# Two-layer graph attention on one core: second-layer gathers of the stream in passes of one slot for eight tiles

## The chip, the core and the metric

The kernel runs on one core of a Trainium2 chip. The metric is the device time of one execution in microseconds (us). One core has TensorE (PE) for matmuls, VectorE (DVE), ScalarE (ACT) and GpSimd (POOL), 16 DMA engines, and SyncE (SP), which here only issues transfers. Each engine works through its own queue in order; semaphores tie the queues together. POOL issues all indirect DMAs ("gathers"): one gather fetches up to 128 rows of a table in HBM, one for each partition, by a column of indices.

## What is computed

Two layers of graph attention over 8192 nodes with 128 features, one head in the first layer and four in the second. The graph is an 8192 x 8192 int32 adjacency matrix with the diagonal set and about four other neighbours in a row.

```python
h = jnp.maximum(_layernorm(x), 0.0)
x = x + _L0_gnn_ref(h, adj, w0, w0_a1, w0_a2)   # e = leaky_relu(f_1 + f_2.T), softmax over adj > 0, times h @ w0
h = jnp.maximum(_layernorm(x), 0.0)
x = x + _L1_gnn_ref(h, adj, W, a)               # the same with 4 heads of 32 features
```

For a node that is: take the table row (features times weight, and the score terms) of each neighbour, form the scores, and add up the rows weighted by their softmax.

## The kernel before

Rows are tiled by 128 partitions: 64 tiles, two to a pair, 32 pairs. The matrix comes in by the pair, eight transfers of 1 MB through a ring of four slots (SP, L423). PE folds each slot (L1010), DVE finds the neighbours in the folded codes and writes a list of up to 16 keys a row, sorted by index; three keys a row are fetched directly (`DIRECT`), the rest of all rows of a tile are packed into two blocks of 128 places (`BLOCKS`), so a tile costs five gathers (`GATHERS`) in each layer. The first layer of a pair runs four steps behind its listing (`LAG`): its ten gathers (`gather_first`, L520), its attention, the sum on PE (`sum_rows`), the layer norm, the projection to a row of the second table, and the store of that row to HBM. This is the **stream**, 31 steps; POOL does `gather_first(g - 3)` in step g.

The second layer of a tile can fetch a neighbour once that neighbour's row of the second table is stored. The kernel starts before all are there. From step `FIRST_EARLY` = 19 on, one **pass** a step gathers for four tiles the first one or two slots (`gather_early`, L539) from the part of the table that exists (`seen_pairs`, the step minus 5, in pairs); a key beyond that part leaves its slot empty and goes to a later one (`early_keys`, L1541). In the next step the class `Early` on DVE turns the fetched rows into a running softmax: scores (L1393 to L1425), their total (L1431), the weighting of the rows (L1437) and of the tile's own row (L1442), and the adding up (L1448). Two buffers hold a pass's rows, so a pass waits until the one two before it is summed, and for the stored tables. Three more passes with three slots for the last twelve tiles are spread between the last first-layer gathers, into the ring's memory.

After the stream comes the **tail**. POOL does what is left of each pair with `gather_late` (L553): 2 x (5 - slots already fetched) gathers, 8, 6 or 4 for a pair. The order is `by_rows`: pairs of 6, then of 4, then of 8. DVE takes a pair when its rows have landed (L1211), PE sends scores and probabilities to packed places and back (L923, L933) and sums (L949 to L958). Six buffers hold late rows. A flag on the lists sends the kernel to a dense form if a tile has more than 256 packed rows.

Of the kernel before, what the change touches and what calls it, by code (L numbers as in the profile page):

```python
# [5 lines left out]
P = 128  # L6
D = 128
HEADS = (1, 4)
MAXH = max(HEADS)
F_DST = D  # L10
# [25 lines left out]
FIRST_EARLY = 19  # L36
# [13 lines left out]
AX = mybir.AxisListType.X  # L50

# [16 lines left out]
def build(nc, x, adj, w0, w0_a1, w0_a2, w1, a1h, out):  # L68
# [7 lines left out]
    assert x.shape[1] == D and NQ > 4 and NQ % 2 == 0 and NG % 2 == 0 and FIRST_EARLY > 2 * LAG  # L76
# [19 lines left out]
    assert all(2 * j + 1 < seen_pairs(j) for j in range(STREAM_EARLY))  # L96
    assert all(early_slots(j) < DIRECT for j in range(STREAM_EARLY)) and 0 < STREAM_EARLY < EARLY
    assert all(early_slots(j) <= early_slots(j + 1) <= DIRECT for j in range(EARLY - 1))
# [7 lines left out]
    with ExitStack() as ctx:  # L106
# [32 lines left out]
        most_early = max(early_slots(j) for j in range(STREAM_EARLY))  # L139
        early_w = QUAD * most_early * GROW  # L140
# [4 lines left out]
        tail_at = (EARLY - STREAM_EARLY) * last_w  # L145
# [3 lines left out]
        def early_rows(j):  # L149
            k = early_slots(j)  # L150
            if j < STREAM_EARLY:
                rows = early_buf[:, j % EARLY_BUFS, 0:QUAD * k * GROW]
            else:
                rows = ring_f[:, (j - STREAM_EARLY) * last_w:(j - STREAM_EARLY) * last_w + QUAD * k * GROW]
            return rows.rearrange("p (k t c) -> p k t c", k=k, t=QUAD)

        def tail_rows(a):
            b, k = late_at[a] % TAIL_BUFS, DIRECT - early_slots(a // 2)
# [56 lines left out]
        early = sb("early", [P, 2, FOUND])  # L215
        more = sb("more", [P, 2, FOUND])
        rest_key = sb("rest_key", [P, 2, CANDS])
        early_score = sb("early_score", [P, 1 + DIRECT, QUAD, MAXH])
        last_score = code_rest[:, 5 * NT:5 * NT + (EARLY - STREAM_EARLY) * (1 + DIRECT) * QUAD * MAXH]            .rearrange("p (j w) -> p j w", j=EARLY - STREAM_EARLY)
# [109 lines left out]
        last_landed = [sem(f"last_landed{b}") for b in range(EARLY - STREAM_EARLY)]  # L329
# [28 lines left out]
        def first_slot(layer, a):  # L358
            return early_slots(a // 2) if layer else 0

        def early_scores(j):
            k = 1 + early_slots(j)
            if j < STREAM_EARLY:
                return early_score[:, 0:k, :, :]
            return last_score[:, j - STREAM_EARLY, 0:k * QUAD * MAXH].rearrange("p (k t h) -> p k t h", k=k, t=QUAD)
# [40 lines left out]
        def _(sp):  # L406
# [28 lines left out]
            with sp.If(dense > 0):  # L435
                for j in range(STREAM_EARLY, EARLY):
                    sp.wait_ge(last_landed[j - STREAM_EARLY], 16 * QUAD * early_slots(j))
# [27 lines left out]
        def _(pool):  # L465
# [59 lines left out]
            def gather_early(j, tiles):  # L525

                seen = seen_pairs(j)
                if j < STREAM_EARLY:
# [1544 lines left out]
```

## Time and profile before

| | us |
|---|---|
| median of three runs | 1184.61 |
| lowest and highest | 1182.70, 1184.97 |
| the profiled execution | 1187.0 |
| its span | 1185.3 |
| busy in the span: PE, DVE, ACT, POOL | 861.6, 696.5, 593.6, 653.0 |

All times of the trace are microseconds from the start of the span. A group of the page gives busy time and the mean of one instruction, then the engine's idle time before them and what ended it. In the timelines the bracket is the engine's idle time before the instruction and what released it; "issue" is time in which it waited for nothing that the profile shows. The granted clock of TensorE is given as a share of 2.4 GHz. The matrix is in by about 780 us.

### The profile page before, as it was taken

How to read it: one execution, taken by the hardware profiler on the slowest of the kernel's cores; microseconds unless marked ns; L12 is line 12 of the kernel's file. 1: busy time of each engine (PE TensorE's matmuls, PEld its weight loads, DVE VectorE, ACT ScalarE, POOL GpSimd, SP SyncE). 2: the span in 40 equal slices, each digit the busy share in tenths (PEclk: the TensorE clock that was granted, in tenths of full speed). 3: DMA queues.
4: the chain of work that ended last, by engine and by line, in shares of the span. 5: the costliest groups of instructions: out<-in, count | busy, mean ns of one | idle time of the engine just before them, and what ended most of it. 6: DMA issues, size and time to landing. Idle time of an engine off the chain costs nothing.

```text
span 1185.3 us, 17682 instructions
## 1 busy us (share of the span) xinstructions
PE 861.6 (73%) x4448; PEld 631.4 (53%) x4448; DVE 696.5 (59%) x3393; ACT 593.6 (50%) x1748; POOL 653.0 (55%) x663
## 2 busy tenths in 40 slices
PE   0786688887878777778878687765551878887776
PEld 0552254555545555445555455445551777777776
DVE  7134547645755764666577766775535666675454
ACT  2861456676676677666666666665332222221110
POOL 1000444354355344455656777777776777777772
PEclk9977677888898889877787868765665777787667
DMA  8799999999999999999999999941122333333231
GB/s 288 296 350 394 412 399 406 394 408 378 405 408 387 405 387 408 389 397 388 394 379 404 396 384 380 393 148 44 40 52 52 66 72 70 72 76 67 65 66 36
DMA packets 86433, 324.57 MB, mean 274 GB/s; under 512 B 16897, under 2 KB 41814, under 8 KB 53568
## 3 DMA queue, kind: packets, MB, share of 16 engines
q1 hardware_dynamic: 49328, 277.65, 59.4%
q0 software_dynamic: 20544, 37.84, 12.5%
q10 hardware_dynamic: 16464, 7.98, 2.7%
q8 instruction: 37, 0.61, 0.2%
q14 instruction: 60, 0.49, 0.1%
HBM read 316.02 MB, written 12.85 MB: 277 GB/s over the span
## 4 chain that ended last, share of the span: by engine, by line
DMA 33%; PE 25%; POOL 16%; issue 10%; ACT 9%; DVE 6%; DVEq 0%; SPq 0%; ACTq 0%; POOLq 0%
DMA ring<-adj 30%; PE ps_code L1010 10%; POOL shared L553 6%; POOL ring L553 6%; PE ps_sum L953 3%; PE ps_sum L958 3%; POOL shared L520 2%; ACT shared L706 2%; POOL ring L539 1%; PE ps_sum L955 1%; PE ps_sum L949 1%; ACT turned_dist L762 1%; PE ps_move L933 1%; PE ps_h L913 1%; PE ps_h L977 1%
## 5 line engine op out<-in xcount | busy, mean ns | idle before, releaser
L520 POOL DMA_INDIRECT shared<-table,idx_all x320 | 319.8, 999 | 389.3 <-DVE idx_all L1645 298.8
L1010 PE MATMUL ps_code<-ring,fold_w 128*128 128x512 fp8e5 x1024 | 347.2, 472 | 109.4 <-DMA ring<-adj 108.8
L1010 PEld LDWEIGHTS ps_code<-ring,fold_w 128*128 128x128 fp8e5 x1024 | 103.6, 114 | 252.8 <-issue 210.4
L553 POOL DMA_INDIRECT shared<-table,idx_all x108 | 109.1, 1010 | 37.4 <-issue 36.5
L1590 DVE COPY keys<-ps_h 128x2 f32<-128x2 f32 x32 | 5.1, 160 | 199.8 <-PE ps_h L969 199.8
L539 POOL DMA_INDIRECT early_buf<-table,idx_all x80 | 90.1, 1126 | 40.5 <-issue 23.5
L553 POOL DMA_INDIRECT ring<-table,idx_all x96 | 93.3, 972 | 29.3 <-issue 28.3
L683 ACT ACTIVATE pick<-shared 128x1024 f32<-128x1024 uint8 x64 | 67.1, 1048 | 70.4 <-PE ps_sum L958 70.4
L953 PE MATMUL ps_sum<-shared,ident 128*128 128x128 f32 x464 | 90.2, 339 | 11.9 <-DVE own L1360 11.7
L691 ACT ACTIVATE score<-score 128x34 f32<-128x34 f32 (+3 forms) x64 | 17.2, 269 | 162.0 <-DVE score L1271 161.7
L669 ACT ACTIVATE code_sb<-ps_code 128x512 f32<-128x512 f32 x64 | 38.1, 595 | 109.2 <-PE ps_code L1010 109.2
L958 PE MATMUL ps_sum<-shared,pick 128*128 128x128 f32 x392 | 75.8, 327 | 19.2 <-ACT shared L716 19.1
L953 PEld LDWEIGHTS ps_sum<-shared,ident 128*128 128x128 f32 x464 | 80.3, 250 | 15.4 <-DVE own L1360 15.3
L933 PEld LDWEIGHTS ps_move<-prob,pick 128*128 128x128 f32 x512 | 75.5, 220 | 24.4 <-DVE prob L1305 19.0
L933 PE MATMUL ps_move<-prob,pick 128*128 128x13 f32 (+1 forms) x512 | 72.6, 281 | 17.2 <-DVE prob L1305 17.2
L958 PEld LDWEIGHTS ps_sum<-shared,pick 128*128 128x128 f32 x392 | 66.0, 238 | 22.4 <-ACT shared L716 22.4
L923 PE MATMUL ps_turn<-back,pick 128*128 128x52 f32 x256 | 40.7, 310 | 46.2 <-DVE back L1211 44.4
L1137 DVE MAX8 code<-code_sb 128x8 f32<-128x512 f32 x64 | 43.9, 686 | 50.6 <-ACT code_sb L669 50.6
L949 PE MATMUL ps_sum<-x_sb,ident 128*128 128x128 f32 x256 | 68.4, 360 | 0.0
L955 PE MATMUL ps_sum<-own,ident 128*128 128x128 f32 x256 | 64.8, 345 | 3.3 <-DVE own L1360 3.3
L613 ACT ACTIVATE h_sb<-x_sb,shift,rstd 128x128 f32<-128x128 f32 x64 | 28.1, 486 | 76.7 <-DVE shift L1677 76.7
L977 PEld LDWEIGHTS ps_h<-keys,pick_map 128*128 128x128 f32 x256 | 41.1, 242 | 41.7 <-DVE pick_map L1605 41.0
(212 smaller groups left out, 1978.7 us busy)
## 6 DMA issues: line engine op xcount, KB each, us to landing
ring<-adj SPq DMA_DIRECT2D x256, 1024.0 KB, 9.3
shared<-table,idx_all POOLq DMA_INDIRECT x428, 2.7
table<-tab ACTq DMA_DIRECT2D x16, 264.0 KB, 17.0
out<-x_sb SPq DMA_DIRECT2D x32, 128.0 KB
table<-tab ACTq DMA_DIRECT2D x27, 132.0 KB, 10.0
ring<-table,idx_all POOLq DMA_INDIRECT x132, 2.6
early_buf<-table,idx_all POOLq DMA_INDIRECT x80, 5.6
table<-tab SPq DMA_DIRECT2D x5, 132.0 KB, 2.2
```

The lines of the kernel that those rows point to most:

```text
L520: nc.gpsimd.indirect_dma_start(to, None, tables[0][0:N, :], bass.IndirectOffsetOnAxis(ap=idx_all[:, 2 * m + s, k:k + 1], axis=0), bounds_c ...
L539: nc.gpsimd.indirect_dma_start(early_rows(j)[:, k, t, :], None, tables[1][0:seen * 2 * P, :], bass.IndirectOffsetOnAxis(ap=idx_all[:, QUAD ...
L553: nc.gpsimd.indirect_dma_start(to, None, tables[1], bass.IndirectOffsetOnAxis(ap=idx_all[:, 2 * a + s, k:k + 1], axis=0))\
L683: nc.scalar.activation(pick[b][:, :, :, :, :].rearrange("p s w k q -> p s (w k q)"), pick8[:, both(g), :, :, :].rearrange("p s w k q -> p ...
L933: done = nc.tensor.matmul(ps_prob[:, BLOCKS * s + k, 0:heads, :], pick[b % 2][:, s, 0, k, :], prob[:, s, 0:heads, 1 + DIRECT:], start=True ...
L949: nc.tensor.matmul(to[:, s, :], ident[:, :], x_sb[:, bass.ds(2 * a + s, 1), :], start=True, stop=False)
L953: nc.tensor.matmul(to[:, s, :], ident[:, :], direct[:, s, k, 0:D], start=False, stop=False)
L955: nc.tensor.matmul(to[:, s, :], ident[:, :], own[:, s, :], start=False, stop=False)
L958: done = nc.tensor.matmul(to[:, s, :], pick[u % 2][:, s, 1, k, :], blocks[:, BLOCKS * s + k, 0:D], start=False, stop=(k == BLOCKS - 1))
L977: done = nc.tensor.matmul(ps_info[:, BLOCKS * s + k, :], pick_map[:, s, k * P:(k + 1) * P], keys[:, s, DIRECT:], start=True, stop=True)
L1010: done = nc.tensor.matmul(ps_code[:, s, :], fold_w[:, fold, :], ring8[:, slot, k, :, 0], start=(fold == 0), stop=(fold == FOLDS - 1))
L1137: nc.vector.max(code[:, b % 2, s, 0:FOUND], code_sb[:, 2 * (b % 2) + s, :]).then_inc(first_codes, 1)
```

## The change

The rule for the passes (`FIRST_EARLY`, `seen_pairs`, `early_slots`) gives way to a table, `STREAM_PASSES`: step, first tile, number of tiles, first slot, number of slots. There are twelve passes in the stream, in steps 16, 17, 19, 22 and 24 to 31, each of eight gathers. Nine take one slot of eight tiles, three take two slots of four tiles. Tiles 8 to 39 are visited twice: the first pass fetches slot 0, a later one, which sees more of the table, slot 1. That second pass scales the running total and the tile's running sum by the change of the row maximum and adds its own slot. If a row's first neighbour was beyond the first pass, the second pass takes it (`second_keys`). Tiles 0 to 7 get one slot, 8 to 51 two, 52 to 63 three, as the last twelve did. The core of the diff (renames of the index and shapes of eight tiles are left out):

```diff
+Pass = namedtuple("Pass", "step first tiles slot slots")
+OCT = 2 * QUAD
+STREAM_PASSES = [Pass(16, 0, OCT, 0, 1), Pass(17, OCT, OCT, 0, 1), Pass(19, 2 * OCT, OCT, 0, 1),
+                 Pass(22, 3 * OCT, OCT, 0, 1), Pass(24, 3 * OCT, OCT, 1, 1), Pass(25, 4 * OCT, OCT, 0, 1),
+                 Pass(26, 2 * OCT, OCT, 1, 1), Pass(27, 10 * QUAD, QUAD, 0, 2), Pass(28, OCT, OCT, 1, 1),
+                 Pass(29, 11 * QUAD, QUAD, 0, 2), Pass(30, 4 * OCT, OCT, 1, 1), Pass(31, 12 * QUAD, QUAD, 0, 2)]
...
-    EARLY = NG // 2
-    STREAM_EARLY = NG - FIRST_EARLY
-
-    def seen_pairs(j):
-        return min(FIRST_EARLY + j, NG) - TABLE_LAG
-
-    def early_slots(j):
-        return 1 + (8 * seen_pairs(j) >= 5 * NG) + (32 * seen_pairs(j) >= 27 * NG)
+    assert x.shape[1] == D and NQ > 4 and NQ % 2 == 0 and NG % 2 == 0 and STREAM_PASSES[0].step > 2 * LAG
+    stream = len(STREAM_PASSES)
+    passes = STREAM_PASSES + [Pass(NG, tile, QUAD, 0, DIRECT) for tile in range(13 * QUAD, NT, QUAD)]
+    at_step = {p.step: e for e, p in enumerate(STREAM_PASSES)}
+    def seen_pairs(e):
+        return passes[e].step - TABLE_LAG
+    def passes_of(a):
+        return [e for e, p in enumerate(passes) if p.first <= 2 * a < p.first + p.tiles]
+    def early_slots(a):
+        return sum(passes[e].slots for e in passes_of(a))
 
     def late_rows(a):
-        return 2 * (GATHERS - early_slots(a // 2))
+        return 2 * (GATHERS - early_slots(a))
...
-            def gather_early(j, tiles):
-
-                seen = seen_pairs(j)
-                if j < STREAM_EARLY:
-                    landed = early_landed[j % EARLY_BUFS]
-                    if j >= EARLY_BUFS:
-                        pool.wait_ge(early_summed, j - EARLY_BUFS + 1)
+            def gather_early(e, tiles):
+                p, seen = passes[e], seen_pairs(e)
+                if e < stream:
+                    landed = early_landed[e % EARLY_BUFS]
+                    if e >= EARLY_BUFS:
+                        pool.wait_ge(early_summed, e - EARLY_BUFS + 1)
                 else:
-                    landed = last_landed[j - STREAM_EARLY]
+                    landed = last_landed[e - stream]
                     pool.wait_ge(adj_folded, 2 * QUARTERS * NG)
-                for g in range(seen_pairs(j - 1) if j else 0, seen):
+                for g in range(seen_pairs(e - 1) if e else 0, seen):
                     pool.wait_ge(table1_stored[g], 16)
                 for t in tiles:
-                    for k in range(early_slots(j)):
+                    for k in range(p.slots):
                         nc.gpsimd.indirect_dma_start(
-                            early_rows(j)[:, k, t, :], None, tables[1][0:seen * 2 * P, :],
-                            bass.IndirectOffsetOnAxis(ap=idx_all[:, QUAD * j + t, k:k + 1], axis=0),
+                            early_rows(e)[:, k, t, :], None, tables[1][0:seen * 2 * P, :],
+                            bass.IndirectOffsetOnAxis(ap=idx_all[:, p.first + t, p.slot + k:p.slot + k + 1], axis=0),
                             bounds_check=seen * 2 * P - 1, oob_is_err=False).then_inc(landed, 16)
...
             for m in range(NG - LAG + 1):
                 gather_first(m)
-                j = m + LAG - 1 - FIRST_EARLY
-                if j >= 0:
-                    gather_early(j, range(QUAD))
-            last = [(j, t) for j in range(STREAM_EARLY, EARLY) for t in range(0, QUAD, 2)]
+                if m + LAG - 1 in at_step:
+                    e = at_step[m + LAG - 1]
+                    gather_early(e, range(passes[e].tiles))
...
                 def add_own(self):
-                    nc.vector.tensor_tensor(self.score[:, 0, :, :], tab[:, self.tiles, F_DST:F_DST + MAXH],
-                                            tab[:, self.tiles, F_SRC:F_SRC + MAXH], ALU.add).then_inc(vec_done, 1)
+                    own_dst = tab[:, self.tiles, F_DST:F_DST + MAXH]
+                    if self.p.slot == 0:
+                        done = nc.vector.tensor_tensor(self.score[:, 0, :, :], own_dst,
+                                                       tab[:, self.tiles, F_SRC:F_SRC + MAXH], ALU.add)
+                    else:
+                        done = nc.vector.tensor_copy(self.score[:, 0, :, :], own_dst)
+                    done.then_inc(vec_done, 1)
                     self.after = steps.inc()
...
                 def row_total(self):
-                    dve.wait_ge(early_exps_ready, self.j + 1)
-                    nc.vector.tensor_reduce(early_total[:, self.tiles, :], self.score.rearrange("p k t h -> p t h k"),
-                                            AX, ALU.add)
+                    dve.wait_ge(early_exps_ready, self.e + 1)
+                    so_far = early_total[:, self.tiles, :]
+                    if self.p.slot == 0:
+                        nc.vector.tensor_reduce(so_far, self.score.rearrange("p k t h -> p t h k"), AX, ALU.add)
+                        return
+                    nc.vector.tensor_tensor(so_far, so_far, self.score[:, 0, :, :], ALU.mult).then_inc(vec_done, 1)
+                    dve.wait_ge(vec_done, steps.inc())
+                    for k in range(self.d):
+                        nc.vector.tensor_tensor(so_far, so_far, self.score[:, 1 + k, :, :], ALU.add)
...
                 def early_keys(self):
 
                     dve.wait_ge(vec_done, self.after)
-                    beyond = float(N - seen_pairs(self.l // 2) * 2 * P)
+                    beyond = [float(N - seen_pairs(e) * 2 * P) for e in passes_of(self.l)]
+                    d = passes[passes_of(self.l)[0]].slots
                     for to in (keys, early):
-                        done = nc.vector.scalar_tensor_tensor(to[:, :, 0:self.d], first[:, :, 0:self.d], beyond,
-                                                              first[:, :, 0:self.d], ALU.is_gt, ALU.mult)
+                        done = nc.vector.scalar_tensor_tensor(to[:, :, 0:d], first[:, :, 0:d], beyond[0],
+                                                              first[:, :, 0:d], ALU.is_gt, ALU.mult)
+                    if len(beyond) > 1:
+                        done = nc.vector.scalar_tensor_tensor(second[:, :, :], first[:, :, 0:1], beyond[0],
+                                                              first[:, :, 0:1], ALU.is_le, ALU.mult)
+                    done.then_inc(vec_done, 1)
+                    self.after = steps.inc()
+                def second_keys(self):
+                    if len(passes_of(self.l)) == 1:
+                        return
+                    beyond = float(N - seen_pairs(passes_of(self.l)[1]) * 2 * P)
+                    dve.wait_ge(vec_done, self.after)
+                    nc.vector.tensor_tensor(second[:, :, :], second[:, :, :], first[:, :, 1:2], ALU.max)\
+                        .then_inc(vec_done, 1)
+                    dve.wait_ge(vec_done, steps.inc())
+                    for to in (keys, early):
+                        done = nc.vector.scalar_tensor_tensor(to[:, :, 1:2], second[:, :, :], beyond, second[:, :, :],
+                                                              ALU.is_gt, ALU.mult)
                     done.then_inc(vec_done, 1)
                     self.after = steps.inc()
...
-                j = g - FIRST_EARLY - 1
-                summing = j >= 0
-                summed = Early(j) if summing else None
+                summing = g - 1 in at_step
+                summed = Early(at_step[g - 1]) if summing else None
```

On POOL, the gathers of steps 22 to 25 of the stream; L520 and L538 are first-layer gathers, L539 and L557 those of the passes. Before, from the pass of step 23:

```order
L539 DMA early_buf<-table,idx_all 128x132 x4
L520 DMA shared<-table,idx_all 128x132 x10
L539 DMA early_buf<-table,idx_all 128x132 x4
L520 DMA shared<-table,idx_all 128x132 x10
L539 DMA early_buf<-table,idx_all 128x132 x8
```

and after, from the pass of step 22:

```order
L557 DMA early_buf<-table,idx_all 128x132 x8
L538 DMA shared<-table,idx_all 128x132 x20
L557 DMA early_buf<-table,idx_all 128x132 x8
L538 DMA shared<-table,idx_all 128x132 x10
L557 DMA early_buf<-table,idx_all 128x132 x8
```

Step 24 has a pass of eight where it had four, step 23 has none (ten gathers of two steps stand in a row), and step 25 has eight in both.

On POOL, the end of the tail; L553 and L571 are late gathers, grouped by the memory that they write. The second half of the run before:

```order
L553 DMA shared<-table,idx_all 128x132 x16
L553 DMA ring<-table,idx_all 128x132 x12
L553 DMA shared<-table,idx_all 128x132 x16
L553 DMA ring<-table,idx_all 128x132 x24
L553 DMA shared<-table,idx_all 128x132 x24
L553 DMA ring<-table,idx_all 128x132 x24
L553 DMA shared<-table,idx_all 128x132 x16
```

and after:

```order
L571 DMA shared<-table,idx_all 128x132 x18
L571 DMA ring<-table,idx_all 128x132 x14
L571 DMA shared<-table,idx_all 128x132 x12
L571 DMA ring<-table,idx_all 128x132 x20
L571 DMA shared<-table,idx_all 128x132 x16
```

Twelve pairs of eight gathers stood at the end, now four; all rows of this line add up to 204 before and 188 after.

On DVE, a piece of step 31, in which the pass of step 30 is summed. Before (the pass has four tiles and two slots):

```order
L1431 TENSOR_REDUCE early_total<-early_score 128x16
L1437 TENSOR_TENSOR early_buf<-early_buf,early_score 128x8x128
L1156 MAX code<-code_rest 128x8
L1295 RECIPROCAL inv<-total 128x2
L1532 MAX first<-cand 128x8 x2
L1633 TENSOR_TENSOR own_key<-info,place 128x52
L1305 TENSOR_TENSOR prob<-score,inv 128x2x17
L1541 SCALAR_TENSOR_TENSOR keys<-first 128x2x3
L1541 SCALAR_TENSOR_TENSOR early<-first 128x2x3
L1442 TENSOR_TENSOR tab<-tab,early_score 128x4x128
```

and after (eight tiles, slot 1):

```order
L1460 TENSOR_TENSOR early_total<-early_total,early_score 128x32
L1463 TENSOR_TENSOR early_total<-early_total,early_score 128x32
L1468 TENSOR_TENSOR early_buf<-early_buf,early_score 128x8x128
L1174 MAX code<-code_rest 128x8
L1313 RECIPROCAL inv<-total 128x2
L1564 MAX first<-cand 128x8 x2
L1685 TENSOR_TENSOR own_key<-info,place 128x52
L1323 TENSOR_TENSOR prob<-score,inv 128x2x17
L1574 SCALAR_TENSOR_TENSOR keys<-first 128x2x3
L1574 SCALAR_TENSOR_TENSOR early<-first 128x2x3
L1473 TENSOR_TENSOR tab<-tab,early_score 128x8x128
```

The reduction became a product and a sum, and the tile's own rows are twice as many elements; further on, one addition of 128x8x128 stands for two of 128x4x128.

## Rows read from the trace of the kernel before

**Rows 1.** The page: chain by engine, and one group of matmuls (busy, mean ns | idle).

```profile
DMA 33%; PE 25%; POOL 16%; issue 10%; ACT 9%; DVE 6%; DVEq 0%; SPq 0%; ACTq 0%; POOLq 0%
...
L953 PE MATMUL ps_sum<-shared,ident 128*128 128x128 f32 x464 | 90.2, 339 | 11.9 <-DVE own L1360 11.7
```

**Rows 2.** Stretches: length; busy PE, PEld, DVE, ACT, POOL; clock, DMA share, GB/s.

```profile
653.00:776.00 123.00, 95.18 (x480) 62.15 (x480) 85.63 (x449) 80.86 (x254) 96.19 (x89) 0.79 1.01 389
...
900.00:1010.00 110.00, 75.30 (x431) 71.03 (x432) 75.95 (x262) 20.99 (x40) 84.85 (x83) 0.70 0.30 64
```

**Rows 3.** Waits of POOL, 60 to 780: us in total, times, longest.

```profile
POOL shared L520 <- DVE idx_all L1645: 298.8, 23, 115.6
```

**Rows 4.** Waits of POOL, 640 to 1185.

```profile
POOL shared L553 <- issue: 36.5, 105, 4.8
```

**Rows 5.** POOL in order of time: start, us, what [idle before <- releaser].

```profile
608.05 1.00 POOL L520 DMA_INDIRECT shared<-table,idx_all  x1 [6.12 <-DVE idx_all L1645]
...
622.12 0.99 POOL L539 DMA_INDIRECT early_buf<-table,idx_all  x1 [1.36 <-DMA table<-tab]
...
630.90 0.99 POOL L520 DMA_INDIRECT shared<-table,idx_all  x1 [3.86 <-DVE idx_all L1645]
...
646.15 0.99 POOL L539 DMA_INDIRECT early_buf<-table,idx_all  x1 [2.34 <-DMA table<-tab]
...
673.92 1.46 POOL L539 DMA_INDIRECT early_buf<-table,idx_all  x1 [0.30 <-issue]
...
809.33 0.99 POOL L539 DMA_INDIRECT ring<-table,idx_all  x1 [2.84 <-DMA table<-tab]
...
900.16 0.97 POOL L553 DMA_INDIRECT shared<-table,idx_all  x1 [4.79 <-issue]
...
950.11 0.94 POOL L553 DMA_INDIRECT shared<-table,idx_all  x1 [0.30 <-issue]
...
1163.48 0.94 POOL L553 DMA_INDIRECT shared<-table,idx_all  x1 [0.30 <-issue]
```

**Rows 6.** DVE in order of time: the first operation of five late pairs.

```profile
1013.37 0.38 DVE L1211 TENSOR_TENSOR back<-place,shared 128x208 f32<-128x208 bf16 x1 [2.52 <-DMA shared<-table,idx_all]
...
1018.92 0.37 DVE L1211 TENSOR_TENSOR back<-place,shared 128x208 f32<-128x208 bf16 x1
...
1026.68 0.37 DVE L1211 TENSOR_TENSOR back<-place,ring 128x208 f32<-128x208 bf16 x1
...
1039.35 0.37 DVE L1211 TENSOR_TENSOR back<-place,ring 128x208 f32<-128x208 bf16 x1
...
1064.77 0.37 DVE L1211 TENSOR_TENSOR back<-place,ring 128x208 f32<-128x208 bf16 x1 [0.44 <-DMA ring<-table,idx_all]
```

**Rows 7.** DVE in order of time: the index write of pairs 0, 17, 23, 28.

```profile
120.25 0.15 DVE L1645 TENSOR_SCALAR idx_all<-packed_key 128x4 uint32<-128x4 f32 x1
...
508.40 0.15 DVE L1645 TENSOR_SCALAR idx_all<-packed_key 128x4 uint32<-128x4 f32 x1
...
653.09 0.15 DVE L1645 TENSOR_SCALAR idx_all<-packed_key 128x4 uint32<-128x4 f32 x1
...
776.40 0.15 DVE L1645 TENSOR_SCALAR idx_all<-packed_key 128x4 uint32<-128x4 f32 x1
```

**Rows 8.** DVE in order of time: two large operations of one pass.

```profile
673.29 1.21 DVE L1437 TENSOR_TENSOR early_buf<-early_buf,early_score 128x1024 f32<-128x1024 f32 x1
...
675.67 0.68 DVE L1442 TENSOR_TENSOR tab<-tab,early_score 128x512 f32<-128x512 f32 x1
```

**Rows 9.** DVE in order of time: two small operations, the second after the first.

```profile
817.50 0.19 DVE L1480 TENSOR_TENSOR rest<-code,top_bit 128x32 f32<-128x32 f32 x1
817.73 0.19 DVE L1465 TENSOR_TENSOR top_bit<-rest,exp_mask 128x32 uint32<-128x32 uint32 x1
```

**Rows 10.** Waits of DVE, 116 to 776.

```profile
DVE keys L1590 <- PE ps_h L969: 181.2, 28, 9.1
```

**Rows 11.** Waits of PE, 116 to 776.

```profile
PE ps_code L1010 <- DMA ring<-adj: 96.2, 111, 2.0
```

More of the change, by code:

```diff
@@ L1 @@
+from collections import namedtuple
 from contextlib import ExitStack
@@ L94, in turn_of @@
         return NG + late_at[a] if layer else a
-    assert all(2 * j + 1 < seen_pairs(j) for j in range(STREAM_EARLY))
-    assert all(early_slots(j) < DIRECT for j in range(STREAM_EARLY)) and 0 < STREAM_EARLY < EARLY
-    assert all(early_slots(j) <= early_slots(j + 1) <= DIRECT for j in range(EARLY - 1))
+    for e, p in enumerate(passes):
+        assert p.step == NG or p.first + p.tiles <= 2 * seen_pairs(e)
+        assert not e or passes[e - 1].step < p.step or p.step == NG
+    assert at_step[NG - 1] == stream - 1
+    for a in range(NG):
+        assert [passes[e].slot for e in passes_of(a)] in ([0], [0, 1])
+        assert early_slots(max(a - 1, 0)) <= early_slots(a) <= DIRECT
     tables = [nc.dram_tensor(f"table{layer}", [N + 1, GROW], F32).ap() for layer in range(2)]
@@ L137, in build @@
         packed = shared[:, direct_w:gath_w].rearrange("p (b k c) -> p b k c", b=L0_BUFS, k=2 * BLOCKS)
[L139 to L140 removed]
+        early_w = max(p.tiles * p.slots for p in STREAM_PASSES) * GROW
         early_buf = sb("early_buf", [P, EARLY_BUFS, early_w])
@@ L328, in build @@
         early_landed = [sem(f"early_landed{b}") for b in range(EARLY_BUFS)]
-        last_landed = [sem(f"last_landed{b}") for b in range(EARLY - STREAM_EARLY)]
+        last_landed = [sem(f"last_landed{b}") for b in range(len(passes) - stream)]
         tail_landed = [sem(f"tail_landed{b}") for b in range(TAIL_BUFS)]
@@ L358, in first_slot, with early_scores @@
         def first_slot(layer, a):
[L359 to L365, printed above, removed]
+            return early_slots(a) if layer else 0
+        def early_scores(e):
+            p = passes[e]
+            k = 1 + p.slots
+            at = early_score if e < stream else last_score[:, e - stream, :]
+            return at[:, 0:k * p.tiles * MAXH].rearrange("p (k t h) -> p k t h", k=k, t=p.tiles)
         def own_f(column, heads, g):
@@ L435, in _ @@
             with sp.If(dense > 0):
-                for j in range(STREAM_EARLY, EARLY):
-                    sp.wait_ge(last_landed[j - STREAM_EARLY], 16 * QUAD * early_slots(j))
+                for e in range(stream, len(passes)):
+                    sp.wait_ge(last_landed[e - stream], 16 * passes[e].tiles * passes[e].slots)
                 for layer in range(2):
@@ L559, in _ @@
                 gather_first(m)
-                j = m + LAG - 1 - FIRST_EARLY
-                if j >= 0:
-                    gather_early(j, range(QUAD))
-            last = [(j, t) for j in range(STREAM_EARLY, EARLY) for t in range(0, QUAD, 2)]
+                if m + LAG - 1 in at_step:
+                    e = at_step[m + LAG - 1]
+                    gather_early(e, range(passes[e].tiles))
+            last = [(e, t) for e in range(stream, len(passes)) for t in range(0, QUAD, 2)]
             for m in range(NG - LAG + 1, NG):
@@ L569, in _ @@
                 gather_early(j, (t, t + 1))
-            for g in range(seen_pairs(EARLY - 1), NG):
+            for g in range(seen_pairs(stream), NG):
                 pool.wait_ge(table1_stored[g], 16)
@@ L872, in _ @@
             with act.Else():
-                for j in range(STREAM_EARLY, EARLY):
-                    early_exps(j)
+                for e in range(stream, len(passes)):
+                    early_exps(e)
                 for i, a in enumerate(by_rows):
@@ L1373, in _, with __init__ @@
             class Early:
-                def __init__(self, j):
-                    self.j, self.d = j, early_slots(j)
-                    self.tiles = slice(QUAD * j, QUAD * (j + 1))
-                    self.rows, self.score = early_rows(j), early_scores(j)
+                def __init__(self, e):
+                    self.e, self.p = e, passes[e]
+                    self.d = self.p.slots
+                    self.tiles = slice(self.p.first, self.p.first + self.p.tiles)
+                    self.rows, self.score = early_rows(e), early_scores(e)
+                    self.fresh = self.score if self.p.slot == 0 else self.score[:, 1:, :, :]
@@ L2022, in _ @@
                 steps.n = listed
-                for g in range(seen_pairs(EARLY - 1), NG):
+                for g in range(seen_pairs(stream), NG):
                     dve.wait_ge(table1_stored[g], 16)
-                last = [Early(j) for j in range(STREAM_EARLY, EARLY)]
+                last = [Early(e) for e in range(stream, len(passes))]
                 for summed in last:
```

78 lines of the change are left out of this document (40 added, 38 removed).

## The prediction

> **What bounds the kernel now.** I read the page's chain first: a third DMA, a quarter PE, a sixth POOL, so no one engine leads throughout [rows 1]. The table of stretches separates two halves: a DMA share of 1.01 while the adjacency streams in (shown for 653 to 776), then 0.30, with POOL at 85 of 110 us [rows 2]. Next I read who waited. Before 780 POOL sat idle 298.8 us for its indices; from 640 on its idle time is nearly all "issue", the 0.30 us between two gathers, and only three waits are longer, for a stored table at 646.15 (2.34) and 809.33 (2.84) and for the flag at 900.16 (4.79) [rows 3 to 5]. So from 646 POOL runs its queue almost without a stop, and what is late at the end is the number of gathers left in it.
>
> The POOL timeline gives the price. Gather 37 of the late ones starts at 950.11, gather 204 (the last) at 1163.48: 213.37 us for 167, so **1.278 us each** [rows 5]. After the last one 21.8 us are left to the end of the span. DVE confirms that it waits for POOL and not the reverse: the first operation of a six-gather pair waits 2.52 us for rows to land, and only in the run of six four-gather pairs, which begins at 1018.92, it doesn't wait [rows 6]. Six gathers take 7.67 us.
>
> **The change, part by part.**
>
> *Gathers.* Before, the stream makes 6 passes of 4 gathers (steps 19 to 24) and 7 of 8 (steps 25 to 31): 80. After it makes 12 of 8: 96. The passes at the end stay at 36, the first layer at 320. Late gathers go from 12 pairs x 8 + 14 x 6 + 6 x 4 = 204 to 4 x 8 + 22 x 6 + 6 x 4 = 188. The total of 640 stays: 16 gathers leave the part in which POOL never rests and go into steps 16 to 24. There POOL waits: 6.12 us before step 24's first-layer gathers, 3.86 and 2.34 in the next step [rows 5]. The one tight place is step 24, whose pass grows from 4 to 8. It starts at 622.12 and would end at about 632.6, so the gathers that began at 630.90 begin some 1.8 us later; the wait of 2.34 us behind them, for a table, takes that up. From 646 on the queue is the same 18 per step as before. Gain: 16 x 1.278 = **-20.4 us**.
>
> *Is the queue of the tail still POOL's?* By the order, the run is 22 pairs of six, six of four, four of eight. For pairs of six DVE has its 2 us wait. During the six of four the other engines fall behind: there they take 6.81 us a pair ((1039.35 - 1018.92) / 3) against POOL's 5.11. Before, two pairs of eight, 10.2 us each on POOL, made that good: at the second of them, 1064.77, DVE waits for rows again [rows 6]. Four such pairs are left, so I keep the 21.8 us after the last gather.
>
> *Transfers in the full stream.* The 16 gathers now move rows while the DMA share is 1.01. The step's pitch, read at the index write that ends it, is (508.40 - 120.25) / 17 = 22.83 us without passes, (653.09 - 508.40) / 6 = 24.12 with four gathers, (776.40 - 653.09) / 5 = 24.66 with eight [rows 7]. A pass of four costs 1.29, of eight 1.83. By passes: before 6 x 1.29 + 7 x 1.83 = 20.6, after 12 x 1.83 = 22.0, so +1.4. By gathers: 16 x 1.83 / 8 = +3.7, and at the rate of the dearer first four, 16 x 0.32 = +5.1. The lower bound is 0: some gathers find no row in the part of the table that exists, and nothing makes it a gain, since no bytes go away. I take **+2.5**, between the first two, as the passes are of the eight kind but each is one more load on full engines.
>
> *DVE in the stream.* The large operations take 0.68 us for 512 elements and 1.21 for 1024 [rows 8]. A pass of 4 tiles x 1 slot has three of 0.68 (2.04 us), 4 x 2 has one of 1.21 and three of 0.68 (3.25), 8 x 1 has three of 1.21 (3.63). Before 6 x 2.04 + 7 x 3.25 = 35.0; after 9 x 3.63 + 3 x 3.25 = 42.4: +7.4. The four second passes multiply the running total and add to it instead of one reduction, two dependent small operations at 0.23 us from start to start [rows 9]: +0.3 each, +1.2. The sixteen pairs with two passes (4 to 19) get four small operations more in their listing, two of them dependent: 0.6 each, +9.6. In all +18.2 us. What hides it: DVE waits 181.2 us in 28 steps for PE's spans, 6.5 each, and PE waits 96.2 us in the same steps for adjacency, 3.4 each [rows 10, 11]. I take it at nothing up to step 30. In step 31 the stream is over and the table that POOL waits 2.84 us for at 809.33 is stored at DVE's end [rows 5]; that step sums a second pass of eight tiles: 0.3 for the total, 0.53 for the own rows, 0.15 less for adding up. **+0.6**, at most the whole step's share of 1.0 and at least 0.
>
> *POOL slowed by DVE.* The gather at 673.92, under the DVE operation of 673.29, takes 1.46 us and not 1.00 [rows 5, 8]. From 646.15 to 806.5 POOL does 116 gathers (7 x 8 and 6 x 10) in 160.3 us, 9.5 above 116 x 1.30, beside 2.04 + 6 x 3.25 = 21.5 us of such operations. After there are 24.7: +1.4 us at the same share, inside the wait of 2.84. Nothing is added; the upper bound is the third rival. The Trainium skill, SBUF — State Buffer, Who interferes with whom, says that a DVE instruction with two inputs in SBUF keeps out a GpSimd instruction that reads SBUF for its whole length; by that, each of these operations could stop POOL fully.
>
> **Sum.** -20.4 + 2.5 + 0.6 = **-17.3 us**. The profiled execution is 1187.0 us (span 1185.3); its counterpart would be 1169.7. The median of the three runs is 1184.6, 2.4 lower, so I say **1167.3**. The constants' own ends (0 to 5.1, 0 to 1.0) give 1164.2 to 1170.3, and a few us of unknown pitch widen this to 1162 to 1172.
>
> **Rivals.**
>
> 1. *DVE paces the stream.* Its step ends in what PE needs for the sums and spans, and those start DVE's next step. For it: in the last steps the two together are as long as the pitch, and steps 17 and 18 get 3.63 us of large operations and some ten small ones where there were none. Against: the two waits of rows 10 and 11 and a DMA share of 1.01. Half of the 18.2 us on the path: -20.4 + 2.5 + 9.1 = -8.8, **1175.8**. All of it, with the transfers at their upper end, is the **slower** case: -20.4 + 5.1 + 18.2 = +2.9, **1187.5**. It decides once over 5/6 of the added DVE time shows in the step pitch.
>
> 2. *The tail is bound by PE and DVE.* Two four-gather pairs were 7.76 us apart [rows 6] (1018.92 to 1026.68); with the two more matmuls of a pair of six, 0.34 each [rows 1], that is 8.44 against POOL's 7.67, and 22 x 0.77 = 17 us would be given back: 1187.0 - 20.4 + 3.1 + 17 - 2.4 = **1184.3**. Against: with the mean of 6.81 it is 7.5, under POOL's pace, and DVE has its wait.
>
> 3. *POOL fully blocked.* If all 24.7 us of large DVE operations stop it, that is 15.2 more than the 9.5 seen, 12.7 after the 2.5 us that the wait at 809.33 gives: -17.3 + 12.7 = -4.6, **1180.0**. That is the rule of the Trainium skill at its full length; the trace agrees in kind and shows under half of it.
>
> 4. *It doesn't do what it says.* The order shows 188 late gathers. Fewer rows found early would overfill a tile's 256 packed places and send the kernel into its dense form. Counted from the drawn adjacency, the fullest tile needs 238 (237 before), so I leave that out.
>
> **Chances.** Forecast 0.68; rival 1 by half 0.10, in full 0.06; rival 2 0.06; rival 3 0.06; better than 1162, with the stream unchanged, 0.04. The range 1162 to 1180 leaves out rival 1 in full, rival 2 and the last: 0.16. A measurement of this kernel can tell 0.2%, 2.4 us. Faster than 1182.2: 0.88; within: 0.06; slower than 1187.0: 0.06.
>
> **What would show it.** POOL's late gathers should number 188 at 1.27 to 1.28 us, and start about 3 us later than 900.16; the last starts near 1146. The wait for the table before the step-25 pass shrinks from 2.34 to under 1, and the one at 809 stays under 3. The pitch over the passes stays under 25.2 us with a DMA share of 1.0; a share under 0.97 or a pitch of 26 would be rival 1. DVE's wait at the head of each six-gather pair stays at 2 us; if it is gone, it is rival 2. A mean of the stream's gathers above 1.3 us (1.13 now) is rival 3. Most likely to be wrong is the +2.5.

## The result

The changed kernel ran at 1171.22 us, median of four runs (1168.92 to 1171.75), beside 1184.59 for the kernel before: a ratio of **0.9883, interval 0.9866 to 0.9899**, or 13.9 us less. The ratio isn't simply that of the two medians, which are 13.4 us apart; a difference in us that stands beside a ratio below is the ratio's, unless it is called one of medians. The forecast was 1167.3 with a range of 1162 to 1180, so the direction and the range held and the gain came out 3.4 us short. Run again in three further sets, with fresh runs of the kernel before each time, the ratio was 0.9896 (0.9872 to 0.992), 0.9858 (0.9832 to 0.9884) and 0.9884 (0.9862 to 0.9906). The four weighted by their intervals make 0.9882 (0.9871 to 0.9892), 14.0 us. The profiled execution took 1171.6 us, its span 1169.9.

### The profile page after: what moved, and what is told of

It is laid out like the page before. It is cut to its first block, busy times and chain, and to the rows that moved or that the text cites. A ratio compares the mean times of both kernels' runs of the same rounds, so it can differ in the third digit from the quotient of the medians.

```text
span 1169.9 us, 17677 instructions
## 1 busy us (share of the span) xinstructions
PE 843.3 (72%) x4416; PEld 617.0 (53%) x4416; DVE 710.0 (61%) x3439; ACT 594.3 (51%) x1747; POOL 654.5 (56%) x663
## 3 DMA queue, kind: packets, MB, share of 16 engines
q0 software_dynamic: 20544, 37.49, 12.4%
## 4 chain that ended last, share of the span: by engine, by line
PE 24%; DMA 22%; POOL 19%; ACT 12%; issue 12%; DVE 9%; DVEq 0%; ACTq 0%; POOLq 0%; SPq 0%
DMA ring<-adj 20%; PE ps_code L1028 9%; POOL shared L571 8%; POOL ring L571 7%; PE ps_sum L971 3%; PE ps_sum L976 3%; ACT shared L724 2%; POOL shared L538 2%; PE ps_h L931 1%; ACT turned_dist L780 1%; PE ps_h L995 1%; ACT code_sb L687 1%; PE ps_sum L967 1%; ACT shared L661 1%; PE ps_sum L973 1%
## 5 line engine op out<-in xcount | busy, mean ns | idle before, releaser
L538 POOL DMA_INDIRECT shared<-table,idx_all x320 | 320.8, 1003 | 385.3 <-DVE idx_all L1697 293.6
L1028 PE MATMUL ps_code<-ring,fold_w 128*128 128x512 fp8e5 x1024 | 341.1, 464 | 101.0 <-DMA ring<-adj 100.6
L557 POOL DMA_INDIRECT early_buf<-table,idx_all x96 | 107.1, 1115 | 32.4 <-issue 28.3
L571 POOL DMA_INDIRECT shared<-table,idx_all x100 | 99.7, 997 | 34.6 <-issue 34.6
L571 POOL DMA_INDIRECT ring<-table,idx_all x88 | 85.5, 972 | 26.8 <-issue 26.8
L971 PE MATMUL ps_sum<-shared,ident 128*128 128x128 f32 x448 | 85.5, 333 | 11.7 <-DVE own L1378 11.7
L971 PEld LDWEIGHTS ps_sum<-shared,ident 128*128 128x128 f32 x448 | 76.2, 245 | 14.4 <-DVE own L1378 14.3
L995 PE MATMUL ps_h<-keys,pick_map 128*128 128x15 f32 x256 | 40.6, 292 | 33.1 <-DVE pick_map L1657 32.9
```

Source lines behind the costliest of these rows:

```text
L538: nc.gpsimd.indirect_dma_start(to, None, tables[0][0:N, :], bass.IndirectOffsetOnAxis(ap=idx_all[:, 2 * m + s, k:k + 1], axis=0), bounds_c ...
L557: nc.gpsimd.indirect_dma_start(early_rows(e)[:, k, t, :], None, tables[1][0:seen * 2 * P, :], bass.IndirectOffsetOnAxis(ap=idx_all[:, p.fi ...
L571: nc.gpsimd.indirect_dma_start(to, None, tables[1], bass.IndirectOffsetOnAxis(ap=idx_all[:, 2 * a + s, k:k + 1], axis=0))\
L971: nc.tensor.matmul(to[:, s, :], ident[:, :], direct[:, s, k, 0:D], start=False, stop=False)
L995: done = nc.tensor.matmul(ps_info[:, BLOCKS * s + k, :], pick_map[:, s, k * P:(k + 1) * P], keys[:, s, DIRECT:], start=True, stop=True)
L1028: done = nc.tensor.matmul(ps_code[:, s, :], fold_w[:, fold, :], ring8[:, slot, k, :, 0], start=(fold == 0), stop=(fold == FOLDS - 1))
```

## The profile after

The page of the changed kernel: the chain by engine, and the late gathers by the memory that they write.

```profile
PE 24%; DMA 22%; POOL 19%; ACT 12%; issue 12%; DVE 9%; DVEq 0%; ACTq 0%; POOLq 0%; SPq 0%
...
L571 POOL DMA_INDIRECT shared<-table,idx_all x100 | 99.7, 997 | 34.6 <-issue 34.6
L571 POOL DMA_INDIRECT ring<-table,idx_all x88 | 85.5, 972 | 26.8 <-issue 26.8
```

There are 188 late gathers, and all of POOL's idle time before them is "issue". POOL in order of time, the places of [rows 5] (start, us, what, idle before and its releaser):

```profile
613.31 1.21 POOL L538 DMA_INDIRECT shared<-table,idx_all  x1 [12.27 <-DVE idx_all L1697]
...
626.52 1.00 POOL L557 DMA_INDIRECT early_buf<-table,idx_all  x1 [0.30 <-issue]
...
650.92 0.99 POOL L557 DMA_INDIRECT early_buf<-table,idx_all  x1 [1.05 <-DMA table<-tab]
...
815.16 0.99 POOL L557 DMA_INDIRECT ring<-table,idx_all  x1 [3.03 <-DMA table<-tab]
...
906.43 0.96 POOL L571 DMA_INDIRECT shared<-table,idx_all  x1 [4.40 <-issue]
...
1147.72 0.94 POOL L571 DMA_INDIRECT shared<-table,idx_all  x1 [0.30 <-issue]
```

The wait before the pass of step 25 shrank from 2.34 to 1.05 us: the larger pass of step 24 used it up, as it was meant to (the prediction had said under 1). The wait for the table before the last passes stayed, 3.03 for 2.84 (under 3 had been said). The late gathers begin 6.3 us later, where about 3 had been said, and the last one starts 15.8 us sooner. After the last one 22.2 us are left (21.8 before).

DVE in order of time: the index write of pairs 0, 28 and 31, for [rows 7].

```profile
122.85 0.15 DVE L1697 TENSOR_SCALAR idx_all<-packed_key 128x4 uint32<-128x4 f32 x1
...
782.11 0.15 DVE L1697 TENSOR_SCALAR idx_all<-packed_key 128x4 uint32<-128x4 f32 x1
...
835.70 0.17 DVE L1697 TENSOR_SCALAR idx_all<-packed_key 128x4 uint32<-128x4 f32 x1
```

Pair 31 came at 830.57 before, so the stream is 5.1 us later at its end, but 2.6 of these are there at pair 0 (120.25 before), where the change has done nothing yet. From pair 0 to pair 31 the stream is 2.5 us longer. Over four profiles of the changed kernel, one in each set, pair 0 came at 120.8 to 122.9 and pair 31 at 833.9 to 835.7; in four kernels below that are the kernel before with something added, pair 0 came at 121.4 to 124.4. So the 2.6 us at pair 0 are scatter between executions.

Two stretches of the stream, for [rows 2] (length; busy PE, PEld, DVE, ACT, POOL; clock, DMA share, GB/s):

```profile
370.00:508.00 138.00, 106.61 (x569) 70.81 (x569) 91.40 (x506) 93.00 (x294) 76.99 (x76) 0.85 1.01 392
...
653.00:776.00 123.00, 96.35 (x481) 63.62 (x482) 88.98 (x450) 80.20 (x251) 95.99 (x89) 0.79 1.00 389
```

The DMA engines are as full as before, with DVE at 91.4 us of 138 where it had 82.8. In the stretch from 653 on the share is 1.00 for 1.01.

## Is the new stream the price, and the tail the gain?

Theory 1 is the prediction's: POOL's queue sets the tail, the DMA engines set the stream, and added DVE work lies beside the transfers. Theory 2 is its first rival: DVE's step sets the stream. Two kernels add one kind of load each to the kernel **before** and gain nothing for it.

DVE work alone:

```diff
@@ Listing.early_keys, for pairs 4 to 19
+ scalar_tensor_tensor(second, first[:, :, 0:1], beyond, ..., is_le, mult)
+ tensor_tensor(second, second, first[:, :, 1:2], max)         # waits for the one before
+ scalar_tensor_tensor(second, second, beyond, ..., is_gt, mult)  x2, each waits
@@ stream_step, steps 11 to 18, ahead of other_codes_of(g, p, 1)
+ tensor_tensor(rows, rows, rows, mult)   # 128x1024 of early_buf, x3, each waits
```

> The kernel before with DVE work of the stream added and no gather moved: four small dependent operations in the listing of pairs 4 to 19, and three dependent operations of 128x1024 in each of steps 11 to 18, about 31 + 13 = 44 us of DVE time, twice and more what the change adds (18.2). Theory 1 (the full DMA engines pace the stream, DVE has 6.5 us of wait a step): the time stays within 0 to +4 us of before. Theory 2 (DVE paces the stream): +22 to +44 us.

Measured: 1199.56 us beside 1186.54, ratio 1.0117 (1.0091 to 1.0143), +13.9 us (10.8 to 16.9). Neither theory holds: it is about 0.3 us of time for each us of DVE work. (In the traces the large operations are busy for 29.3 us, and the small ones for 10.2, about 12 with the waits between them.)

Gathers alone:

```diff
@@ POOL, after gather_first(m), m = 8 to 15 (steps 11 to 18)
+ for t in range(8):
+     indirect_dma_start(early_buf[:, 0, t * GROW:(t + 1) * GROW], None, tables[0][0:N, :], idx_all[:, t, 1:2], ...)
```

> The kernel before with 64 gathers added in steps 11 to 18, eight a step, where POOL waits about 10 us a step, each of real rows of the first table, nothing else changed. Theory 1: they cost transfer time in the full stream, 0.14 to 0.32 us each by the step pitches, +9 to +20 us in all. Theory 2: no DVE work, so 0.

Measured: 1198.55 us, ratio 1.0115 (1.0086 to 1.0143), +13.6 us, **0.21 us for each gather** (0.16 to 0.27). The added gathers take time in which POOL was idle, and the transfers still cost, as theory 1 says; sixteen make 3.4 us. The two profiles differ in what became of the DMA engines. Stretch 320 to 500 of the kernel with gathers added, and of that with DVE work added:

```profile
320.00:500.00 180.00, 143.10 (x689) 91.72 (x686) 103.35 (x590) 116.00 (x356) 132.58 (x133) 0.75 1.01 388
```

```profile
320.00:500.00 180.00, 136.84 (x701) 87.95 (x702) 134.57 (x631) 117.79 (x357) 69.85 (x70) 0.84 0.97 373
```

With gathers the DMA engines stay full (1.01) and the step takes longer. TensorE's granted clock is lower there too, 0.75 for 0.86 before, but PE still waits for adjacency as before, 26.7 us for 26.8, so it isn't PE that lengthens the step. With DVE work the share falls to 0.97, and the waits of the two engines on either side of the ring say why. SP (which waits until PE has folded a slot) and PE (which waits for adjacency to land), in the same stretch of the kernel before:

```profile
SPq L423 <- PE ps_code L1010: 143.9, 63, 5.6
PE ps_code L1010 <- DMA ring<-adj: 26.8, 35, 1.8
```

and with DVE work added:

```profile
SPq L425 <- PE ps_code L1014: 143.6, 59, 7.7
PE ps_code L1014 <- DMA ring<-adj: 16.5, 12, 2.5
```

PE waits less for data, and SP's longest wait for a free slot grew from 5.6 to 7.7 us: the slots came free late, and the engines had nothing to do for a moment. The changed kernel keeps its share (1.01 in each stretch to 653, 1.00 after) and PE's wait (25.4 us), though SP's longest wait is 7.3 there.

The two kinds of DVE work were then taken apart, each alone in the kernel before. A third theory stands beside the two now: only the large DVE operations cost time in the stream, 0.3 to 0.4 us for each us.

> The kernel before with only the small dependent operations in the listing of pairs 4 to 19 (about 13 us of DVE time). The run with both kinds gained nothing over before until step 11, in which its large operations begin, so theory 3 says 0 to +1 us here. Theory 2 (any DVE time counts alike, 13.9 of 44 us) says +4.

> The kernel before with only the three operations of 128x1024 in each of steps 11 to 18 (about 31 us of DVE time). Theory 3: +11 to +13 us, nearly all of what the run with both kinds lost. Theory 2: +10. Theory 1: 0 to +4.

Measured, in one set with 29 runs of the kernel before (1185.83): small operations 1186.43, ratio 0.9999 (0.9983 to 1.0015), nothing to within 2 us; large ones 1192.68, ratio 1.0062 (1.0041 to 1.0083), +7.4 us (4.9 to 9.8), which is in none of the three ranges expected. The DMA share in the stretch 320 to 500 is 1.01 with the small ones and 0.98 with the large ones. So the sixteen longer listings of the change, over half of its added DVE work, cost nothing that shows, and large operations cost about 0.25 us per us where three of them are put into one step, 0.9 us a step. The two don't add up to the 13.9 of the run with both; both kinds met in the same steps there, but why the sum is more than its parts stays open.

The decisive run keeps the new stream and takes the gain back:

```diff
@@ gather_late(a), for the first eight pairs of the tail, for each tile s
+ indirect_dma_start(extra_rows(a)[:, s, :], None, tables[1], idx_all[:, 2 * a + s, 2:3])
+     .then_inc(tail_landed[late_at[a] % TAIL_BUFS], 16)    # memory that nothing reads
```

> The changed kernel with sixteen gathers added back in the tail, two for each of its first eight pairs, into memory that nothing reads: 204 late gathers as before, with the stream of the changed kernel. What is left against before is the price of the changed stream alone. Theory 1 (the prediction's terms): +3.1 us, ratio 1.0026, and +20.4 us against the changed kernel. Theory 3 (formed on the first runs: large DVE operations cost 0.3 to 0.4 us of stream per us, so the 7.4 us added cost +3 on top of 3.4 for the gathers): +6 to +7, ratio 1.005 to 1.006.

> The changed kernel once more, unaltered, as the common measure of this set. The prediction's sum (-17.3 us) gives a ratio to before of 0.9854, the first measurement was 0.9883 with an interval of 0.9866 to 0.9899.

Measured: with 204 late gathers again the time is 1189.2 us, ratio to before **1.0028 (1.0015 to 1.004)**: the new stream costs 3.4 us (1.8 to 4.7), against 3.1 in the prediction's sum (2.5 + 0.6). Theory 3, with 6 to 7, is out. The changed kernel beside it: 1172.26 us, 16.9 us less by the medians and 15.6 by the ratios (12.4 to 18.8), which is under the +20.4 expected.

The next run asks what a gather in the tail costs when 32 are added (`4 <= a < 20` in the edit above).

> The changed kernel unaltered, beside the next run, to price the tail's gathers in timed runs. In the profiles POOL's late gathers start every 1.27 us without a gap; the medians of the second set gave only 16.9 us for sixteen. If that was scatter, this comes out near 1168 to 1170 (ratio 0.986 to 0.988); if the lean tail is held up elsewhere by about 3 us, near 1172 (0.989 to 0.990).

> The changed kernel with 32 gathers added in the tail, two for each of its first sixteen pairs, into memory that nothing reads: 220. If POOL paces the tail throughout: 32 x 1.274 = +40.8 us against the changed kernel, and +20.4 against the kernel with sixteen added (1189.2), so about 1210. If the lean tail is held up by 3 us elsewhere, +37 against the changed kernel, but still +20 against the one with sixteen.

Measured: 1167.65 us (0.9858) for the changed kernel and 1208.62 (1.0195, 1.0174 to 1.0216) with 32 more: +41.0 us by the medians, **1.28 us a gather**, and 39.9 by the ratios, 1.25 each (1.12 to 1.37). That is the prediction's price, 1.278. Against all four sets of the changed kernel (0.9882), though, sixteen cost 17.3 us (15.4 to 19.2) and 32 cost 37.1 (34.3 to 39.9): 1.08 and 1.16 each.

## How far does POOL set the tail?

The next run takes gathers away from the tail until something else is late. It leaves out the fetch of all direct rows there; the other engines do their full work on what lies in the buffers.

```diff
@@ gather_late(a)
- for k in range(d, GATHERS):
+ for k in range(DIRECT, GATHERS):
```

> The changed kernel without the direct gathers of the tail: four gathers a pair, 128 and not 188 (it leaves out the fetch of the direct rows, the other engines do all their work on what the buffers hold). If POOL alone paced the tail far below its present rate, this would give 60 x 1.278 = -77 us against the changed kernel. Theory 1 says that the other engines come next at 6.8 to 7.5 us a pair, so -5 to -25 us, and that is what is left to gain by fewer gathers. If the tail isn't POOL's at all, 0.

Measured: 1155.12 us, ratio 0.974 (0.971 to 0.9769), so 16 to 17 us under the changed kernel for 60 gathers (77 us of POOL's time), in the range of theory 1. The profile is of the fastest of its executions, 1147.2 us. POOL now waits for buffers. Its waits from 895 on (us in total, times, longest), and DVE's first operation of three pairs in a row:

```profile
POOL ring L574 <- PE ps_sum L979: 19.8, 12, 2.8
POOL shared L574 <- PE ps_sum L979: 19.8, 11, 2.8
```

```profile
970.82 0.37 DVE L1232 TENSOR_TENSOR back<-place,shared 128x208 f32<-128x208 bf16 x1
...
977.87 0.37 DVE L1232 TENSOR_TENSOR back<-place,ring 128x208 f32<-128x208 bf16 x1
...
984.84 0.38 DVE L1232 TENSOR_TENSOR back<-place,ring 128x208 f32<-128x208 bf16 x1
```

No wait stands at any of them: PE and DVE need 7.0 us for a pair of six in these rows, at a granted clock of 0.84, and 6.8 in the mean of the 14 pairs from 970.82 to 1066.49, against POOL's 7.67. In the slower executions it will be somewhat more: 8 us of time over 32 pairs would be 0.25 a pair (an estimate). So the second rival (8.44) was too dear, and the headroom is small. In the changed kernel's tail DVE waits at nearly each pair of six:

```profile
1010.38 0.37 DVE L1229 TENSOR_TENSOR back<-place,shared 128x208 f32<-128x208 bf16 x1 [1.90 <-DMA shared<-table,idx_all]
...
1084.86 0.37 DVE L1229 TENSOR_TENSOR back<-place,ring 128x208 f32<-128x208 bf16 x1
...
1140.51 0.38 DVE L1229 TENSOR_TENSOR back<-place,shared 128x208 f32<-128x208 bf16 x1 [2.64 <-DMA shared<-table,idx_all]
...
1150.68 0.37 DVE L1229 TENSOR_TENSOR back<-place,shared 128x208 f32<-128x208 bf16 x1 [4.20 <-DMA shared<-table,idx_all]
```

It is behind from 1084.86 on, in the six pairs of four and the first two of eight, and waits again at the third. Four pairs of eight were enough, with one to spare. So at the end of the changed kernel DVE waits for POOL's rows, as it did before.

A step that was free takes one more pass, and leaves no pair of eight:

```diff
- Pass(22, 3 * OCT, OCT, 0, 1), Pass(24, 3 * OCT, OCT, 1, 1), ...
+ Pass(22, 3 * OCT, OCT, 0, 1), Pass(23, 0, OCT, 1, 1), Pass(24, 3 * OCT, OCT, 1, 1), ...
```

> The changed kernel with a thirteenth pass in the free step 23: slot 1 of tiles 0 to 7, so that eight more gathers leave the tail (188 to 180) and no pair of eight is left. Theory 1: -10.2 + 1.8 for the transfers = -8.4 us against the changed kernel, ratio to before about 0.981. If the other engines already pace the tail of pairs of six: -1 to -4, ratio 0.985 to 0.988. If the second passes' DVE work paces the stream (theory 2), half of the gain or more is lost the same way, with a longer pitch after step 23.

> The kernel with the thirteenth pass (step 23, slot 1 of tiles 0 to 7) once more, on the same chip as the changed kernel. Eight gathers fewer in the tail are worth 10.2 us and the last pair, of six and not of eight, ends 3 us sooner after its last gather by the profiles; the eight transfers in the stream cost 8 x 0.21 = 1.7. Expected 8 to 11 us under the changed kernel if POOL still paces all of its tail; 4 to 7 if PE and DVE pace the first pairs (of four gathers now) and that time isn't won back.

> The changed kernel unaltered, as the measure for the run beside it; 0.986 to 0.990 of before by the three earlier sets.

Measured: 1164.97 us (0.9826, 0.9799 to 0.9852) in one set, between the two expectations, and in another 1162.02 (**0.9799, 0.9773 to 0.9825**) beside 1170.07 for the changed kernel: 8.1 us faster than the change by the medians and 10 by the ratios, and 22 to 24 faster than before. That is within the 8 to 11 expected if POOL paces the tail. The tail now starts with the pairs of four, where PE and DVE are late; in the profile of the first set DVE waits for rows again from here:

```profile
1066.67 0.37 DVE L1229 TENSOR_TENSOR back<-place,ring 128x208 f32<-128x208 bf16 x1
...
1074.61 0.38 DVE L1229 TENSOR_TENSOR back<-place,ring 128x208 f32<-128x208 bf16 x1 [0.83 <-DMA ring<-table,idx_all]
```

That is the 23rd of the 32 pairs; in the profile of the other set it is the 17th. In both DVE waits at every pair from there to the last, so POOL still sets the end. How much a further pass would give was not run: the run without the direct gathers, with 1155.1 us, leaves 7 to 10 us at most in the tail, and DVE would catch up later still.

## Why the prediction held, and where it missed

**The tail** (-20.4 us). The mechanism held, and the price nearly. Late gathers start 1.274 us apart in the trace after ((1147.72 less the start of the 37th, 955.37) / 151), and the tail from pair 31's index write to the end of the span fell from 354.7 to 334.2 us, that is by 20.5. Over more profiles it is 352.8 to 354.7 with the tail of the kernel before (five profiles) and 331.4 to 335.0 in the changed kernel (four), 20.0 apart in the mean. In timed runs an added gather cost 1.08 to 1.28 us, by what it is compared with. The pairs of eight at the end made the lag good, and the end after the last gather stayed (22.2 us for 21.8).

**Transfers and DVE in the stream** (+2.5 and +0.6). Their sum held: 3.4 (1.8 to 4.7) by the run with the gathers put back. Its parts were argued more loosely than the sum deserves. A gather in the full stream costs 0.21 us, so transfers alone make 3.4 (2.5 to 4.2). "DVE at nothing up to step 30" is right for the small operations, as their own run shows, but not in general: the run with large ones cost 7.4. What it puts into each of eight steps is three operations of 128x1024, just what one pass of eight tiles brings. The change does that to steps 17 and 18 only; in the other steps it adds 0.4 to 1.6 us of large operations or takes some out (steps 21, 22 and 24). At the price of that run the 7.4 us that the change adds would cost 1.8 us. Whether they do isn't shown; with the 3.4 of the transfers it would come out at 5.2, above the interval of the whole. The two profiles put side by side above give 2.5 us from pair 0 to pair 31, but that is one execution of each: see below.

**POOL slowed by DVE** (0). Held. POOL ran the 116 gathers from 650.92 to 812.1, where its wait for the table begins, in 161.2 us against 160.3: +0.9, and 1.4 had been worked out. The mean of the passes' gathers in the stream is 1.12 us (1.13 before). The change's own trace shows single gathers blocked for longer, though. DVE, three operations of one pass:

```profile
680.90 1.22 DVE L1468 TENSOR_TENSOR early_buf<-early_buf,early_score 128x1024 f32<-128x1024 f32 x1
...
683.28 1.22 DVE L1473 TENSOR_TENSOR tab<-tab,early_score 128x1024 f32<-128x1024 f32 x1
...
685.84 1.22 DVE L1480 TENSOR_TENSOR tab<-tab,early_buf 128x1024 f32<-128x1024 f32 x1
```

and POOL beside them:

```profile
681.09 1.90 POOL L557 DMA_INDIRECT early_buf<-table,idx_all  x1 [0.30 <-issue]
683.29 2.07 POOL L557 DMA_INDIRECT early_buf<-table,idx_all  x1 [0.30 <-issue]
685.67 1.00 POOL L557 DMA_INDIRECT early_buf<-table,idx_all  x1 [0.31 <-issue]
```

The first gather starts 0.19 us after its operation, the second 0.01 us, and both end 0.86 to 0.87 us after the operation does. So does every gather of the passes in this stretch that starts under such an operation, whatever its start. The third gather starts 0.17 us before the operation and takes its plain 1.00. The Trainium skill, SBUF — State Buffer, Who interferes with whom, says that the one that issues second is blocked until the first is done when a DVE operation has two inputs in SBUF and the GpSimd one reads SBUF. These rows agree: the block lasts to the operation's end. The prediction's "under half of it" is therefore a matter of how many gathers meet an operation in that order, and how early in it. That is where the third rival fails: of the three operations above the last cost POOL nothing. In the 116 gathers 21 were lengthened, by 10.4 us in all, beside 24.7 us of large operations.

**From the profiled execution to the median** (-2.4). Held, though it may look as if it failed. The sum made against the profile gave 1169.7, and the changed kernel came out at 1171.2, nearer to that than to 1167.3. But the -17.3 us are a difference, and a difference belongs on the typical time of the kernel before. That is 1184.6, and 1184.0 to 1186.5 in the further sets; its profiled execution, with 1187.0, was one slower draw (it ran from 1181.1 to 1190.1 in all sets). 1184.6 - 17.3 is 1167.3. That 1169.7 lies closer is luck: a start that is 2.4 us too high offsets most of a gain that is 3.4 too large. The four profiled executions of the changed kernel, one in each set, took 1171.6, 1167.0, 1171.2 and 1169.8.

**What is left.** The miss is in the -17.3 us: the four sets together give 14.0 (12.8 to 15.3), while the measured parts give 20.4 - 3.4 = 17.0. No run says which part holds the 3 us. Two observations point to both. The stream from pair 0 to pair 31 took 711.7 to 713.7 us in the four profiles of the changed kernel, and 715.4 and 719.5 in the two kernels with gathers added in the tail, whose stream is the same; it took 710.3 in the kernel before and 708.7 in that with the small operations. By the means of these profiles the new stream costs 4.7 us, not 2.5, and single executions scatter by more than the price. And the timed runs against all four sets make a tail gather 1.08 or 1.16 us, not 1.278, which for sixteen is 17.3 to 18.6. The changed kernel itself ran from 1165.5 to 1177.2. So the size of the gain is known, and how it splits is not, to about 3 us.

**The rivals.** DVE pacing the stream in full (1187.5) is out by the run with the gathers put back, at 3.4 us for the new stream, and by half (1175.8, that is 11.6 for the stream) as well; its mechanism exists, at a load that the change stays under. The tail bound by PE and DVE (1184.3) is out by the 6.8 to 7.0 us a pair, and by DVE's waits of 1.5 to 2.4 us at all but the first four pairs of six. POOL fully blocked (1180.0) is out by the 161.2 us.

## What to carry to other kernels

When an engine works through a fixed queue with no gap to the end, move entries of the queue into the time in which it still waits: each is worth its full pitch, whatever the engine's busy share over the span says, until the next engine's pace per unit of work is reached, and a run that leaves out far too many entries measures that limit at once. The place that takes them has a price of its own even where the moved engine is idle there; put the load there alone, without the gain, and price it. Put a sum of differences onto the median of the kernel before, not onto its one profiled execution, and don't call a number right that two errors brought together. A stage's length read from one profile of each kernel can scatter by more than the term that you look for.

## What the runs showed of the hardware

- An indirect gather of 128 rows of 132 f32 elements (528 bytes) keeps POOL for 0.94 to 1.00 us where nothing blocks it, and in a row of 150 and more the starts are 1.27 to 1.28 us apart. Beside DMA engines with a share of 1.01 each costs the stream 0.21 us (0.16 to 0.27).
- Added DVE work under full DMA engines is neither simply hidden nor simply paid: 10 us of small operations over sixteen steps cost nothing to within 2 us, 29 us of large ones over eight steps cost 7.4, both together 13.9.
- A gather that starts under a DVE operation of two SBUF inputs ends 0.86 to 0.88 us after that operation, so one that starts 0.01 us after an operation of 1.22 us takes 2.07 us in place of 1.00; one that starts 0.16 us before it is not lengthened.
